# Four of TensorE's banks for the expert tiles, one for the attention's projections, issued behind the tile's first expert step

## The chip, the cores and the metric

The kernel runs on one core of a Trainium2 chip, in fp32. The metric is the device time of one execution in microseconds (us); of several runs the median is given. Everything below is read from one profiled execution of the kernel before and from the run times.

## What is computed

Two layers, each `x = x + s * silu(f)`, where `s` is an attention and `f` a mixture of experts, both applied to the same layer norm of `x` (32 x 256 tokens, 128 features). The change lies in the second layer:

```python
def _L1_attn_ref(x, Wqkv, Wproj, bproj):
    qkv = einsum('bnm,fm->bnf', x, Wqkv).reshape(b, n, 16, 24)
    q, k, v = qkv[..., :8], qkv[..., 8:16], qkv[..., 16:]
    attn = softmax(einsum('bnhd,bngd->bnhg', q, k) / 8)
    out = einsum('bnhg,bngd->bnhd', attn, v).reshape(b, n, -1)
    return einsum('bni,mi->bnm', out, Wproj) + bproj

def _L1_ffn_ref(x, gate_w, gate_b, w1, b1, w2, b2, w3, b3):
    probs = softmax(x @ gate_w.T + gate_b)
    topi = top_k(probs, 2)
    ...
    for e in range(8):
        h = relu(x @ w1[e] + b1[e])
        h = relu(h @ w2[e] + b2[e])
        h = h @ w3[e] + b3[e]
        out = out + cw[..., e:e + 1] * h
```

The attention is over the 16 heads of one token, not over tokens: each token has its own 16 x 16 score matrix.

## The kernel before, in words

Each engine has its own program, written out by hand, and they meet by counting semaphores; an engine works strictly in its written order. Layer 0 comes first (attention, then experts by loops). Then the second layer: 8192 tokens are 64 attention tiles of 128 tokens (index g), and, sorted by their pair of chosen experts, at most 91 expert tiles of 128 rows (index k, `NT2`). Attention tiles 0 to 15 (`G1` = 16) run alone, while GpSimd scatters the rows into the expert order; from g = 16 on every attention tile has two expert steps beside it: `steps(g)` gives k = 2(g - 16) - 1 and 2(g - 16).

Expert step k on TensorE (`expert_step`, all lines are those of the kernel before): `rows_T3(k + 1)` transposes the rows of the next tile (L1378), `out1(k - 1)` makes the last layer of the tile before (L1397, L1398), `hidden2(k)` (L1390) and `hidden1(k + 1)` (L1384) the layers between. ScalarE copies the transpose (L690), applies the relus (L695, L701) and weighs the first expert's output (`weigh_first`, L708); VectorE weighs and adds the second one (`weigh_second`, L1087), which also waits until the scatter of row buffer k - 4 has landed; GpSimd scatters the sum (L557). All of tile k lies in bank 3 + k % 3, so the transpose of tile k waits until tile k - 3 is weighed (semaphore `d_y`).

Attention tile g: TensorE projects q, k and v (`qkv1`, L1414, bank 1 + g % 2); ScalarE copies k and v out of the bank (`copy_kv`, L730); VectorE multiplies q with k straight from the bank (`product`, L1041, 128 x 2048) and sums over the head's 8 columns (`scores`, L1048). In every fourth tile (g % 4 = 0) TensorE does this sum instead (`sum_parts`, L1424; ScalarE copies it, L735; `parts_back`, L1434). VectorE subtracts the maxima (L1053, L1056), ScalarE takes the exponentials (`exps`, L724), VectorE sums them (`denominators`, L1061), GpSimd multiplies them with v (`weigh_v`, L534), and TensorE sums over the heads two tiles later (`sum_heads`, L1458), four tiles into bank 7. Once per four tiles VectorE inverts the denominators (L1074), ScalarE spreads them (L739), TensorE turns them (`inverses_T`, L1466), ScalarE copies them (L743), VectorE multiplies them into bank 7's sums (`heads_out`, L1080), and TensorE projects the result (`project`, L1473, L1474). The first `sum_heads` of the next four tiles waits for `heads_out`, since it writes the same bank.

The order of one tile on each engine stands in the functions `tile1`. TensorE: `qkv1(g + 1)`, `sum_heads`, `sum_parts` (every fourth), first expert step, `parts_back`, `inverses_T`, second expert step, `project`. ScalarE: `copy_kv(g + 1)`, `exps` of the tile before where TensorE summed it, `copy_parts`, first expert step, the copies for the denominators, second expert step, `exps(g)`. VectorE's order:

```python
if g < NTILE:
    product(g)
...
        if g == i * TB + TB + 2 + late(i):
            heads_out(i)
...
    if g < NTILE and not on_pe(g):
        scores(g)
```

with the denominators of the tile before ahead of `heads_out`, and the two `weigh_second` before and behind `scores`.

Of the kernel before, what the change touches and what calls it, by code (L numbers as in the profile page):

```python
# [8 lines left out]
P = 128  # L9
TB = 4  # L10
# [3 lines left out]
H, HD = 16, 8  # L14
# [20 lines left out]
NX2 = 12  # L35
NW2 = 4
G1 = 16
# [40 lines left out]
def two_layers(nc, x, w4, wo, w1b, w2, wqkv, wproj, gate, wl, cols, rows, b2, consts, out):  # L78
# [21 lines left out]
    def on_pe(g):  # L100

        return g < G1 or g % TB == 0
# [24 lines left out]
    with ctx:  # L127
# [245 lines left out]
        def wait_weighed(eng, g):  # L373
# [3 lines left out]
            else:  # L377
                eng.wait_ge(b_avp.sem, b_avp.at(g - G1, 1))

        def tiles(i):  # L380
            return bass.ds(i * TB, TB)

# [195 lines left out]
        def _(act):  # L578
# [108 lines left out]

            def copy_T(k):
                act.wait_ge(d_T.sem, d_T.at(k, 1))
                av_(x2T[k % 2], banks[3 + k % 3][:, 0:P], ACT.Copy).then_inc(d_xT.sem, 1)  # L690

            def relu1(k):
                act.wait_ge(d_h1.sem, d_h1.at(k, 1))
                for e in range(2):
                    r = av_(h1s[k % 2][:, e * P:(e + 1) * P], banks[3 + k % 3][:, (e + 1) * P:(e + 2) * P], ACT.Relu, bias=wab[k % NW2][:, e, 3 * P:3 * P + 1])  # L695
                r.then_inc(d_r1.sem, 1)

            def relu2(k):
                act.wait_ge(d_h2.sem, d_h2.at(k, 1))
                for e in range(2):  # L700
                    r = av_(h2s[k % 2][:, e * P:(e + 1) * P], banks[3 + k % 3][:, (e + 1) * P:(e + 2) * P], ACT.Relu, bias=wab[k % NW2][:, e, 3 * P + 1:3 * P + 2])  # L701
                r.then_inc(d_r2.sem, 1)

            def weigh_first(k):
                act.wait_ge(d_o.sem, d_o.at(k, 1))
                if k >= 2:
                    act.wait_ge(d_y.sem, d_y.at(k, -1))
                av_(ya[k % 2], banks[3 + k % 3][:, P:2 * P], ACT.Copy, scale=x2s[k % NX2][:, P + 1:P + 2]).then_inc(d_ya.sem, 1)  # L708
# [17 lines left out]
            def copy_kv(g):  # L726
                act.wait_ge(b_qkvp.sem, b_qkvp.at(g, 1))
                if g >= TB:
                    wait_weighed(act, g - TB)
                av_(kvs[:, g % TB], banks[1 + g % 2][:, 0:3 * P].rearrange("p (h c) -> p h c", h=H)[:, :, HD:3 * HD], ACT.Copy).then_inc(b_kv.sem, 1)  # L730

            def copy_parts(g):

# [18 lines left out]
                av_(ex, lg, ACT.Exp).then_inc(b_ex.sem, 1)  # L752

            def tile1(g):
                if g + 1 < NTILE:
                    copy_kv(g + 1)
                if 1 <= g <= NTILE and on_pe(g - 1):
                    exps(g - 1)
                if g < NTILE and on_pe(g):
                    copy_parts(g)  # L760
                for k in steps(g)[:1]:
                    expert_step(k)
                for i in range(NB):
# [29 lines left out]
        def _(dve):  # L793
# [242 lines left out]
            def product(g):  # L1036

                dve.wait_ge(b_kv.sem, b_kv.at(g, 1))
                q_b = banks[1 + g % 2][:, 0:3 * P].rearrange("p (h c) -> p h c", h=H)[:, :, 0:HD].unsqueeze(2).to_broadcast([P, H, H, HD])
# [42 lines left out]
            def weigh_second(k):  # L1082

                dve.wait_ge(d_ya.sem, d_ya.at(k, 1))
                if k >= 4:
                    dve.wait_ge(d_sc[k % 4], k // 4 * 16)
                v.scalar_tensor_tensor(y2[k % 4], banks[3 + k % 3][:, 2 * P:3 * P], x2s[k % NX2][:, P + 2:P + 3], ya[k % 2], ALU.mult, ALU.add).then_inc(d_y.sem, 1)  # L1087

            def gate1(i):

# [169 lines left out]
        def _(pe):  # L1260
# [112 lines left out]

            def rows_T3(k):
                pe.wait_ge(d_x[k % NX2], (k // NX2 + 1) * 16)
                if k >= 3:
                    pe.wait_ge(d_y.sem, d_y.at(k, -2))
                nc.tensor.transpose(banks[3 + k % 3][:, 0:P], x2s[k % NX2][:, 0:P], ident[:, :]).then_inc(d_T.sem, 1)  # L1378

            def hidden1(k):  # L1380
                pe.wait_ge(d_w[k % NW2], (k // NW2 + 1) * 32)
                pe.wait_ge(d_xT.sem, d_xT.at(k, 1))
                for e in range(2):
                    r = mm(banks[3 + k % 3][:, (e + 1) * P:(e + 2) * P], wab[k % NW2][:, e, 0:P], x2T[k % 2], start=True, stop=True)  # L1384
                r.then_inc(d_h1.sem, 1)

            def hidden2(k):
                pe.wait_ge(d_r1.sem, d_r1.at(k, 1))
                for e in range(2):
                    r = mm(banks[3 + k % 3][:, (e + 1) * P:(e + 2) * P], wab[k % NW2][:, e, P:2 * P], h1s[k % 2][:, e * P:(e + 1) * P], start=True, stop=True)  # L1390
                r.then_inc(d_h2.sem, 1)

            def out1(k):
                pe.wait_ge(d_r2.sem, d_r2.at(k, 1))
                for e in range(2):
                    dst = banks[3 + k % 3][:, (e + 1) * P:(e + 2) * P]
# [13 lines left out]

            def qkv1(g):
                if g >= 2:
                    pe.wait_ge(b_qk.sem, b_qk.at(g, -1))
                mm(banks[1 + g % 2][:, 0:3 * P], xT_all[:, g // TB, g % TB * P:(g % TB + 1) * P], wqkv_sb[:, :], start=True, stop=True).then_inc(b_qkvp.sem, 1)  # L1414

            def sum_parts(g):

# [57 lines left out]
                last.then_inc(b_s.sem, 1)  # L1475

            def tile1(g):
                if g + 1 < NTILE:
                    qkv1(g + 1)
                for n in summed_in(g):  # L1480
                    sum_heads(n)
# [1 line left out]
                    sum_parts(g)  # L1483
                for k in steps(g)[:1]:
                    expert_step(k)
                if g < NTILE and on_pe(g):
                    parts_back(g)
                for i in range(NB):
# [76 lines left out]
```

## Time and profile before

| | |
|---|---|
| median of 3 runs (lowest to highest) | 1107.83 us (1104.71 to 1109.47) |
| profiled execution | 1106.7 us |
| its span, first to last instruction | 1104.9 us |
| TensorE busy | 905.9 us (82%) |
| VectorE busy | 792.5 us (72%) |
| GpSimd busy | 567.8 us (51%) |
| ScalarE busy | 495.5 us (45%) |
| chain that ended last | TensorE 54%, GpSimd 11%, "issue" 11%, VectorE 9%, DMA 7%, ScalarE 3% |

The shares of busy time are means over stages that differ. The chain is followed back from the last instruction to what released each piece of work. Layer 1 with its experts fills the span from about 700 to 1064 us; its attention tiles without experts lie ahead of that, and the last gates and the output behind it.

### The profile page before, as it was taken

How to read it: one execution, taken by the hardware profiler on the slowest of the kernel's cores; microseconds unless marked ns; L12 is line 12 of the kernel's file. 1: busy time of each engine (PE TensorE's matmuls, PEld its weight loads, DVE VectorE, ACT ScalarE, POOL GpSimd, SP SyncE). 2: the span in 40 equal slices, each digit the busy share in tenths (PEclk: the TensorE clock that was granted, in tenths of full speed). 3: DMA queues.
4: the chain of work that ended last, by engine and by line, in shares of the span. 5: the costliest groups of instructions: out<-in, count | busy, mean ns of one | idle time of the engine just before them, and what ended most of it. 6: DMA issues, size and time to landing. Idle time of an engine off the chain costs nothing.

```text
span 1104.9 us, 21652 instructions
## 1 busy us (share of the span) xinstructions
PE 905.9 (82%) x6507; PEld 787.5 (71%) x6508; DVE 792.5 (72%) x1524; ACT 495.5 (45%) x1439; POOL 567.8 (51%) x397
## 2 busy tenths in 40 slices
PE   0759999799999999954854888699998999988951
PEld 0335555499999999953833777588888888888840
DVE  6737777556666666649758999577777887777865
ACT  1326666443434343424611222355655656655622
POOL 0164555112222222233203888477787788887785
PEclk9889999899999999985556999799999999999975
DMA  9999000001111111124002111345545455545246
GB/s 255 233 222 134 26 26 29 15 26 37 36 36 33 36 31 32 36 67 98 1 0 79 38 43 39 77 116 139 135 132 147 130 139 150 142 128 147 77 116 189
DMA packets 117992, 98.67 MB, mean 89 GB/s; under 512 B 12121, under 2 KB 111333, under 8 KB 117920
## 3 DMA queue, kind: packets, MB, share of 16 engines
q1 hardware_dynamic: 108608, 80.84, 30.9%
q0 software_dynamic: 9312, 16.94, 4.9%
q8 instruction: 36, 0.59, 0.2%
q14 instruction: 36, 0.29, 0.1%
HBM read 65.76 MB, written 34.26 MB: 91 GB/s over the span
## 4 chain that ended last, share of the span: by engine, by line
PE 54%; POOL 11%; issue 11%; DVE 9%; DMA 7%; ACT 3%; SPq 3%; POOLq 0%; DVEq 0%; ACTq 0%
PE bank L1337 12%; PE bank L1348 11%; POOL xs L552 7%; PE bank L1458 5%; PE bank L1291 4%; PE bank L1292 4%; DMA gs<-work 3%; PE bank L1271 3%; DMA xs<-work 2%; PE bank L1398 2%; PE bank L1390 2%; DVE bank L1048 2%; POOL gs L557 2%; PE bank L1384 2%; SPq L420 2%
## 5 line engine op out<-in xcount | busy, mean ns | idle before, releaser
L534 POOL TENSOR_TENSOR work<-work 128x2048 f32<-128x2048 f32 x48 | 195.6, 4075 | 62.4 <-ACT work L724 42.5
L517 POOL DMA_INDIRECT gs<-work x72 | 71.1, 987 | 200.6 <-DVE work L971 196.4
L1458 PEld LDWEIGHTS bank<-ident,work 128*128 128x128 f32 x1024 | 117.7, 144 | 54.3 <-issue 37.1
L1458 PE MATMUL bank<-ident,work 128*128 128x128 f32 x1024 | 126.5, 278 | 29.8 <-DVE work L1080 21.4
L1041 DVE TENSOR_TENSOR work<-bank,work 128x2048 f32<-128x2048 f32 x64 | 146.0, 2282 | 0.2 <-ACT work L730 0.2
L1337 PE MATMUL bank<-work 128*128 128x128 f32 x1152 | 142.1, 277 | 0.0
L1348 PE MATMUL bank<-wts,work 128*128 x1152 | 140.2, 275 | 0.0
L1337 PEld LDWEIGHTS bank<-work 128*128 128x128 f32 x1152 | 136.3, 194 | 0.0
L1348 PEld LDWEIGHTS bank<-wts,work 128*128 128x128 f32 x1152 | 134.2, 192 | 0.0
L552 POOL DMA_INDIRECT xs<-wts,pos_i x64 | 82.9, 1295 | 37.7 <-issue 19.2
L557 POOL DMA_INDIRECT gs<-work x91 | 90.8, 998 | 21.0 <-issue 18.8
L638 ACT ACTIVATE work<-bank 128x128 f32<-128x128 f32 x72 | 20.0, 278 | 154.4 <-PE bank L1329 154.4
L977 DVE TENSOR_SCALAR work<-bank,work 128x128 f32<-128x128 f32 x288 | 80.8, 344 | 6.8 <-PE bank L1337 4.9
L493 POOL DMA_INDIRECT xs<-work x56 | 55.0, 981 | 59.2 <-DVE work L909 45.8
L961 DVE COPY work<-wts 128x1032 f32 x72 | 50.4, 699 | 47.0 <-issue 46.1
L644 ACT ACTIVATE work<-bank,work 128x128 f32<-128x128 f32 x288 | 81.9, 374 | 1.6 <-PE bank L1337 1.4
L1048 DVE TENSOR_REDUCE bank<-work 128x256 f32<-128x2048 f32 x36 | 82.2, 2284 | 0.0
L1291 PE MATMUL bank<-work,wm 128*128 128x512 f32 x128 | 67.2, 607 | 0.0
L1292 PE MATMUL bank<-work,wm 128*128 128x512 f32 x128 | 66.0, 598 | 0.0
L1398 PE MATMUL bank<-work 128*128 128x128 f32 x364 | 65.4, 275 | 0.0
L1087 DVE SCALAR_TENSOR_TENSOR work<-bank,work 128x128 f32<-128x128 f32 x91 | 30.7, 337 | 44.8 <-ACT work L708 34.1
L1414 PE MATMUL bank<-wqkv_sb,s_all 128*128 128x384 f32 x128 | 53.5, 500 | 10.6 <-DVE tab L1218 9.4
(216 smaller groups left out, 1864.4 us busy)
## 6 DMA issues: line engine op xcount, KB each, us to landing
work<-in_wl SPq DMA_DIRECT2D x182, 193.5 KB, 2.6
wts<-gs SPq DMA_DIRECT2D x16, 512.0 KB, 7.0
xs<-work SPq DMA_DIRECT2D x13, 458.5 KB, 13.7
work<-xs SPq DMA_DIRECT2D x91, 65.5 KB, 2.5
xs<-work SPq DMA_DIRECT2D x8, 580.5 KB, 12.7
work<-xs SPq DMA_DIRECT2D x72, 64.5 KB, 1.8
x_all<-in_x SPq DMA_DIRECT2D x8, 512.0 KB, 7.3
out<-x_all SPq DMA_DIRECT2D x16, 256.0 KB, 2.3
```

What stands on the lines that cost most here:

```text
L534: nc.gpsimd.tensor_tensor(av[g % 2].rearrange("p (g h d) -> p g h d", g=H, h=H), a_b, v_b, ALU.mult).then_inc(b_avp.sem, 1)
L552: nc.gpsimd.indirect_dma_start(xs2, bass.IndirectOffsetOnAxis(pos2_i[:, t:t + 1], 0), xrow[:, t, :], None).then_inc(scat2, 16)
L557: nc.gpsimd.indirect_dma_start(gs2, bass.IndirectOffsetOnAxis(x2s[k % NX2][:, P:P + 1].bitcast(i32), 0), y2[k % 4], None, bounds_check=nto ...
L644: r = av_(hs[b][:, c, :], banks[2 + 2 * b][:, c * P:(c + 1) * P], ACT.Relu, bias=wc[b][:, 0, FF + c:FF + c + 1])
L1041: v.tensor_tensor(prod[g % 2].rearrange("p (h g d) -> p h g d", h=H, g=H), q_b, k_b, ALU.mult).then_inc(b_qk.sem, 1)
L1048: link(v.tensor_reduce(score(g), prod[g % 2].rearrange("p (s d) -> p s d", d=HD), X, ALU.add))
L1291: mm(dst, wm[:, m, 0, :], xnT[p][:, :, 1:SEQ + 1], start=True, stop=False)
L1292: mm(dst, wm[:, m, 1, :], xnT[p][:, :, 0:SEQ], start=False, stop=True).then_inc(a_proj.sem, 1)
L1337: last = mm(banks[2 + 2 * b + e][:, c * P:(c + 1) * P], wc[b][:, e, c * P:(c + 1) * P], xsT[b], start=True, stop=True)
L1348: last = mm(banks[6 + b][:, 0:P], hs[b][:, n, :], w2x[:, bass.ds(cl + e, 1), c, :], start=(n == 0), stop=(n == 2 * FC - 1))
L1398: r = mm(dst, h2s[k % 2][:, e * P:(e + 1) * P], wab[k % NW2][:, e, 2 * P:3 * P], start=False, stop=True)
L1458: last = mm(banks[heads_bank(i)][:, t * P:(t + 1) * P], av[n % 2][:, g * P:(g + 1) * P], ident[:, :], is_transpose=True, start=(g == 0), s ...
```

## The change

The expert tiles rotate through banks 2 to 5 instead of 3 to 5, so the transpose of tile k waits for the weighing of tile k - 4. The projections of tiles 16 to 63 use bank 1 alone; tiles 0 to 15 still use banks 1 and 2. With one bank, `qkv1(g)` waits for the product of tile g - 1. From g = 16 on `qkv1(g + 1)` on TensorE and `copy_kv(g + 1)` on ScalarE are issued behind the tile's first expert step instead of at the tile's front. The same replacement of the bank's index is made in all expert functions of TensorE, ScalarE and VectorE; one of each is shown.

```diff
+        def qkv_bank(g):
+            return banks[1 + g % 2 if g < G1 else 1]
...
-                av_(x2T[k % 2], banks[3 + k % 3][:, 0:P], ACT.Copy).then_inc(d_xT.sem, 1)
+                av_(x2T[k % 2], banks[2 + k % 4][:, 0:P], ACT.Copy).then_inc(d_xT.sem, 1)
...
             def tile1(g):
-                if g + 1 < NTILE:
+                if g < G1:
                     copy_kv(g + 1)
...
                 for k in steps(g)[:1]:
                     expert_step(k)
+                if G1 <= g < NTILE - 1:
+                    copy_kv(g + 1)
...
-                q_b = banks[1 + g % 2][:, 0:3 * P].rearrange(...)
+                q_b = qkv_bank(g)[:, 0:3 * P].rearrange(...)
...
-                if k >= 3:
-                    pe.wait_ge(d_y.sem, d_y.at(k, -2))
-                nc.tensor.transpose(banks[3 + k % 3][:, 0:P], x2s[k % NX2][:, 0:P], ident[:, :]).then_inc(d_T.sem, 1)
+                if k >= 4:
+                    pe.wait_ge(d_y.sem, d_y.at(k, -3))
+                nc.tensor.transpose(banks[2 + k % 4][:, 0:P], x2s[k % NX2][:, 0:P], ident[:, :]).then_inc(d_T.sem, 1)
...
             def qkv1(g):
                 if g >= 2:
-                    pe.wait_ge(b_qk.sem, b_qk.at(g, -1))
-                mm(banks[1 + g % 2][:, 0:3 * P], ...)
+                    pe.wait_ge(b_qk.sem, b_qk.at(g, -1 if g < G1 else 0))
+                mm(qkv_bank(g)[:, 0:3 * P], ...)
...
             def tile1(g):
-                if g + 1 < NTILE:
+                if g < G1:
                     qkv1(g + 1)
...
                 for k in steps(g)[:1]:
                     expert_step(k)
+                if G1 <= g < NTILE - 1:
+                    qkv1(g + 1)
                 if g < NTILE and on_pe(g):
                     parts_back(g)
```

TensorE, from the end of the first expert step of a tile with g % 4 = 1 to the start of the next tile (L1466 is `inverses_T`, L1414 the projection, L1458 the sum over heads), before:

```order
L1384 MATMUL bank<-work 128x128 x2
L1466 MATMUL bank<-ident,work 128x128 x4
L1378 MATMUL bank<-ident,work 128x128
L1397 MATMUL bank<-ident,work 128x128
L1398 MATMUL bank<-work 128x128
L1397 MATMUL bank<-ident,work 128x128
L1398 MATMUL bank<-work 128x128
L1390 MATMUL bank<-work 128x128 x2
L1384 MATMUL bank<-work 128x128 x2
L1414 MATMUL bank<-wqkv_sb,s_all 128x384
L1458 MATMUL bank<-ident,work 128x128 x16
```

and with the change, whose lines stand five further down (L1419 is the projection, L1463 the sum over heads):

```order
L1389 MATMUL bank<-work 128x128 x2
L1419 MATMUL bank<-wqkv_sb,s_all 128x384
L1471 MATMUL bank<-ident,work 128x128 x4
L1383 MATMUL bank<-ident,work 128x128
L1402 MATMUL bank<-ident,work 128x128
L1403 MATMUL bank<-work 128x128
L1402 MATMUL bank<-ident,work 128x128
L1403 MATMUL bank<-work 128x128
L1395 MATMUL bank<-work 128x128 x2
L1389 MATMUL bank<-work 128x128 x2
L1463 MATMUL bank<-ident,work 128x128 x16
```

The projection moved from the front of the next tile, ahead of the sum over heads, to the place between the first expert step and `inverses_T`.

ScalarE, from the front of a tile with g % 4 = 0 to the first copy of its second expert step (L730 copies k and v, L735 the summed parts, L739 spreads the inverses), before:

```order
L730 ACTIVATE work<-bank 128x256
L735 ACTIVATE work<-bank 128x256
L690 ACTIVATE work<-bank 128x128
L708 ACTIVATE work<-bank,work 128x128
L701 ACTIVATE work<-bank,work 128x128 x2
L695 ACTIVATE work<-bank,work 128x128 x2
L739 ACTIVATE work<-work 128x512
L690 ACTIVATE work<-bank 128x128
```

and with the change (L733 copies k and v, L738 the parts, L742 spreads the inverses):

```order
L738 ACTIVATE work<-bank 128x256
L693 ACTIVATE work<-bank 128x128
L711 ACTIVATE work<-bank,work 128x128
L704 ACTIVATE work<-bank,work 128x128 x2
L698 ACTIVATE work<-bank,work 128x128 x2
L733 ACTIVATE work<-bank 128x256
L742 ACTIVATE work<-work 128x512
L693 ACTIVATE work<-bank 128x128
```

The copy of k and v moved from the tile's front to the place behind the first step's relu, ahead of the spreading and of the second step's first copy.

## Rows read from the trace of the kernel before

**Rows 1.** Busy time by engine in a stretch of 30 us, TensorE's granted clock (PEclk) behind it

```profile
885.00:915.00 30.00, 28.33 (x231) 25.85 (x231) 23.76 (x29) 18.22 (x60) 24.61 (x13) 1.00 0.53 143
```

**Rows 2.** Waits from 705 to 1055 us: us in total, times, longest

```profile
PE bank L1458 <- DVE work L1080: 18.9, 12, 1.6
...
DVE work L1087 <- DMA gs<-work: 9.9, 12, 2.2
PE bank L1378 <- DVE work L1087: 7.4, 12, 1.1
```

**Rows 3.** Timeline of TensorE in tiles 38 to 42: start, length, what [idle before it, releaser]

```profile
869.63 1.94 PE L1458 MATMUL bank<-ident,work 128*128 128x128 f32 x16 [1.55 <-DVE work L1080]
...
875.11 0.27 PE L1473 MATMUL bank<-ident,cols_sb 128*128 128x128 f32 x1
...
876.44 0.81 PE L1414 MATMUL bank<-wqkv_sb,s_all 128*128 128x384 f32 x2
...
884.94 1.94 PE L1424 MATMUL bank<-ident,work 128*128 128x128 f32 x16
886.72 0.27 PE L1378 MATMUL bank<-ident,work 128*128 128x128 f32 x1
...
888.61 0.29 PE L1378 MATMUL bank<-ident,work 128*128 128x128 f32 x1
...
890.63 0.81 PE L1414 MATMUL bank<-wqkv_sb,s_all 128*128 128x384 f32 x2
891.28 1.91 PE L1458 MATMUL bank<-ident,work 128*128 128x128 f32 x16
893.03 0.27 PE L1378 MATMUL bank<-ident,work 128*128 128x128 f32 x1
...
894.70 0.60 PE L1466 MATMUL bank<-ident,work 128*128 128x128 f32 x4
895.21 0.30 PE L1378 MATMUL bank<-ident,work 128*128 128x128 f32 x1
...
896.91 0.81 PE L1414 MATMUL bank<-wqkv_sb,s_all 128*128 128x384 f32 x2
899.30 1.94 PE L1458 MATMUL bank<-ident,work 128*128 128x128 f32 x16 [1.58 <-DVE work L1080]
```

**Rows 4.** Timeline of VectorE: `heads_out` of tiles 22 and 58

```profile
746.79 0.68 DVE L1080 TENSOR_TENSOR work<-bank,work 128x512 f32<-128x512 f32 x1
...
1020.35 0.68 DVE L1080 TENSOR_TENSOR work<-bank,work 128x512 f32<-128x512 f32 x1
```

**Rows 5.** Timeline of VectorE in tiles 41 and 42

```profile
888.36 2.28 DVE L1041 TENSOR_TENSOR work<-bank,work 128x2048 f32<-128x2048 f32 x1
...
894.99 2.28 DVE L1041 TENSOR_TENSOR work<-bank,work 128x2048 f32<-128x2048 f32 x1
...
898.14 0.42 DVE L1061 TENSOR_REDUCE work<-work 128x16 f32<-128x256 f32 x1 [0.55 <-ACT work L724]
898.48 0.68 DVE L1080 TENSOR_TENSOR work<-bank,work 128x512 f32<-128x512 f32 x1
```

**Rows 6.** Groups by line, ScalarE: the copy of k and v; count, busy us, mean ns

```profile
L730 ACT ACTIVATE work<-bank 128x256 f32<-128x256 f32 x64 | 24.9, 389 | 46.9 <-PE bank L1414 43.2 <-DVE work L1070 2.7
```

**Rows 7.** Timelines of GpSimd and VectorE: a scatter and the weighing that waited

```profile
826.98 1.02 POOL L557 DMA_INDIRECT gs<-work  x1 [0.15 <-issue]
...
831.64 0.35 DVE L1087 SCALAR_TENSOR_TENSOR work<-bank,work 128x128 f32<-128x128 f32 x1 [1.29 <-DMA gs<-work]
```

**Rows 8.** Timelines of TensorE and VectorE where the expert steps begin

```profile
700.96 0.47 PE L1378 MATMUL bank<-ident,work 128*128 128x128 f32 x1 [9.78 <-DMA work<-xs]
...
710.62 2.28 DVE L1041 TENSOR_TENSOR work<-bank,work 128x2048 f32<-128x2048 f32 x1
```

**Rows 9.** Timeline of TensorE: two sums over heads behind long waits

```profile
681.04 1.94 PE L1458 MATMUL bank<-ident,work 128*128 128x128 f32 x16 [2.47 <-DVE work L1080]
...
1061.02 3.68 PE L1458 MATMUL bank<-ident,work 128*128 128x128 f32 x16 [4.58 <-POOL work L534]
```

More of the change, by code:

```diff
@@ L694, in relu1 @@
                 for e in range(2):
-                    r = av_(h1s[k % 2][:, e * P:(e + 1) * P], banks[3 + k % 3][:, (e + 1) * P:(e + 2) * P], ACT.Relu, bias=wab[k % NW2][:, e, 3 * P:3 * P + 1])
+                    r = av_(h1s[k % 2][:, e * P:(e + 1) * P], banks[2 + k % 4][:, (e + 1) * P:(e + 2) * P], ACT.Relu, bias=wab[k % NW2][:, e, 3 * P:3 * P + 1])
                 r.then_inc(d_r1.sem, 1)
@@ L700, in relu2 @@
                 for e in range(2):
-                    r = av_(h2s[k % 2][:, e * P:(e + 1) * P], banks[3 + k % 3][:, (e + 1) * P:(e + 2) * P], ACT.Relu, bias=wab[k % NW2][:, e, 3 * P + 1:3 * P + 2])
+                    r = av_(h2s[k % 2][:, e * P:(e + 1) * P], banks[2 + k % 4][:, (e + 1) * P:(e + 2) * P], ACT.Relu, bias=wab[k % NW2][:, e, 3 * P + 1:3 * P + 2])
                 r.then_inc(d_r2.sem, 1)
@@ L707, in weigh_first @@
                     act.wait_ge(d_y.sem, d_y.at(k, -1))
-                av_(ya[k % 2], banks[3 + k % 3][:, P:2 * P], ACT.Copy, scale=x2s[k % NX2][:, P + 1:P + 2]).then_inc(d_ya.sem, 1)
+                av_(ya[k % 2], banks[2 + k % 4][:, P:2 * P], ACT.Copy, scale=x2s[k % NX2][:, P + 1:P + 2]).then_inc(d_ya.sem, 1)
             def expert_step(k):
@@ L729, in copy_kv @@
                     wait_weighed(act, g - TB)
-                av_(kvs[:, g % TB], banks[1 + g % 2][:, 0:3 * P].rearrange("p (h c) -> p h c", h=H)[:, :, HD:3 * HD], ACT.Copy).then_inc(b_kv.sem, 1)
+                av_(kvs[:, g % TB], qkv_bank(g)[:, 0:3 * P].rearrange("p (h c) -> p h c", h=H)[:, :, HD:3 * HD], ACT.Copy).then_inc(b_kv.sem, 1)
             def copy_parts(g):
@@ L1038, in product @@
                 dve.wait_ge(b_kv.sem, b_kv.at(g, 1))
-                q_b = banks[1 + g % 2][:, 0:3 * P].rearrange("p (h c) -> p h c", h=H)[:, :, 0:HD].unsqueeze(2).to_broadcast([P, H, H, HD])
+                q_b = qkv_bank(g)[:, 0:3 * P].rearrange("p (h c) -> p h c", h=H)[:, :, 0:HD].unsqueeze(2).to_broadcast([P, H, H, HD])
                 k_b = kvs[:, g % TB, :, 0:HD].unsqueeze(1).to_broadcast([P, H, H, HD])
@@ L1086, in weigh_second @@
                     dve.wait_ge(d_sc[k % 4], k // 4 * 16)
-                v.scalar_tensor_tensor(y2[k % 4], banks[3 + k % 3][:, 2 * P:3 * P], x2s[k % NX2][:, P + 2:P + 3], ya[k % 2], ALU.mult, ALU.add).then_inc(d_y.sem, 1)
+                v.scalar_tensor_tensor(y2[k % 4], banks[2 + k % 4][:, 2 * P:3 * P], x2s[k % NX2][:, P + 2:P + 3], ya[k % 2], ALU.mult, ALU.add).then_inc(d_y.sem, 1)
             def gate1(i):
@@ L1383, in hidden1 @@
                 for e in range(2):
-                    r = mm(banks[3 + k % 3][:, (e + 1) * P:(e + 2) * P], wab[k % NW2][:, e, 0:P], x2T[k % 2], start=True, stop=True)
+                    r = mm(banks[2 + k % 4][:, (e + 1) * P:(e + 2) * P], wab[k % NW2][:, e, 0:P], x2T[k % 2], start=True, stop=True)
                 r.then_inc(d_h1.sem, 1)
@@ L1389, in hidden2 @@
                 for e in range(2):
-                    r = mm(banks[3 + k % 3][:, (e + 1) * P:(e + 2) * P], wab[k % NW2][:, e, P:2 * P], h1s[k % 2][:, e * P:(e + 1) * P], start=True, stop=True)
+                    r = mm(banks[2 + k % 4][:, (e + 1) * P:(e + 2) * P], wab[k % NW2][:, e, P:2 * P], h1s[k % 2][:, e * P:(e + 1) * P], start=True, stop=True)
                 r.then_inc(d_h2.sem, 1)
@@ L1395, in out1 @@
                 for e in range(2):
-                    dst = banks[3 + k % 3][:, (e + 1) * P:(e + 2) * P]
+                    dst = banks[2 + k % 4][:, (e + 1) * P:(e + 2) * P]
                     mm(dst, wab[k % NW2][:, e, 3 * P + 2:WL].to_broadcast([P, P]), ident[:, :], is_transpose=True, start=True, stop=False)
@@ L1412, in qkv1 @@
                 if g >= 2:
-                    pe.wait_ge(b_qk.sem, b_qk.at(g, -1))
-                mm(banks[1 + g % 2][:, 0:3 * P], xT_all[:, g // TB, g % TB * P:(g % TB + 1) * P], wqkv_sb[:, :], start=True, stop=True).then_inc(b_qkvp.sem, 1)
+                    pe.wait_ge(b_qk.sem, b_qk.at(g, -1 if g < G1 else 0))
+                mm(qkv_bank(g)[:, 0:3 * P], xT_all[:, g // TB, g % TB * P:(g % TB + 1) * P], wqkv_sb[:, :], start=True, stop=True).then_inc(b_qkvp.sem, 1)
             def sum_parts(g):
```

## Prediction, made before the result was known

> **What bounds the kernel now.** I read the busy shares first, then the waits, then the rows of single groups of tiles. In the stretch with the experts (705 to 1050 us of the span) TensorE is the fullest engine: in 30 us around tiles 40 to 43 it is busy 28.33 us, GpSimd 24.61, VectorE 23.76, and its clock is at its upper level throughout [rows 1]. So the time of this stretch is TensorE's work plus TensorE's waits. The waits view names two that matter: before the sum over heads (L1458), for VectorE's `heads_out` (L1080), 18.9 us in 12 waits, all alike; and before the experts' first transpose (L1378), for the weighing that frees its bank (L1087), 7.4 us in 12. It also shows VectorE waiting for scatters of GpSimd to land, 9.9 us in 12 [rows 2].
>
> The work repeats every four tiles; call them by g mod 4. Tile 0 also sums its scores on TensorE (L1424, L1434), tile 1 turns the denominators (L1466), tile 2 waits for `heads_out` and projects (L1473), tile 3 has nothing extra. From one start to the next, TensorE's blocks last [rows 3]: projection 0.65 (890.63 to 891.28), sum over heads 1.75, expert step 1.67 (893.03 to 894.70), denominators 0.51, score parts 1.78 (884.94 to 886.72), their way back 0.22 (886.72 + 1.67 to 888.61), output projection 1.33. Four tiles are 4 x (0.65 + 1.75 + 2 x 1.67) + 0.51 + 1.78 + 0.22 + 1.33 = 26.80 us. From `heads_out` of tile 22 to that of tile 58 nine groups take 273.56 us, 30.40 each [rows 4]: 3.6 us of waits per group. The quiet group shown takes 29.67 (869.63 to 899.30); 1.74 of it (896.91 + 0.65 to 899.30) is the wait for `heads_out`, the other 1.13 small waits, mostly between a tile's two expert steps [rows 3].
>
> **The change part by part.** *Four banks.* The transpose of step k now waits for the weighing of k - 4 instead of k - 3. In a tile's second step that was the last thing VectorE did in this tile; now it is the one before the long score reduction, some 3 us earlier. These waits go. The same holds where a late scatter held the weighing up, as far as only the bank carried it to TensorE.
>
> *One bank for the projections.* A projection now waits for the product of the tile before it. In the rows tile 41's product ends at 888.36 + 2.28 = 890.64 [rows 5], and the next projection's new place would be at about 893.03 + 1.67 - 0.65 = 894.05 [rows 3]: the wait costs nothing. The Trainium skill (Perfetto Trace Analysis, Optimizing Tensor Performance) says that independent matmul groups should rotate through different PSUM banks, so that the evacuation of one overlaps the matmuls of the next. By that rule alone the experts' 7.4 us would be gained, 1100.4, and the projections would pay for losing their second bank; by the rows they don't pay for the bank, but for the place.
>
> *The projection between the two steps.* TensorE's 0.65 us fills the place where the second step waited for ScalarE's relu of the first; so I take all of the 1.13 and of the larger waits as gone. But in tile 2 the projection used to run inside the wait for `heads_out`, where it was free. It now runs behind, as plain work: the wait grows by 0.65 at least, to 2.39.
>
> *The copy and the product behind it.* The projection of the next tile ends 0.81 us after its start [rows 3], ScalarE copies keys and values in 0.39 [rows 6], and about 0.08 lies between engines: VectorE's product can start 1.28 us after the projection, that is 1.67 + 1.28 = 2.95 after the first step's start. In tile 0 it started 888.36 - 886.72 = 1.64 after it [rows 3, 5]. So it is 1.31 later against that step, and 0.66 later in the order of the work, since the step itself lost a projection ahead of it. In tiles 2 and 3 the delay falls into VectorE's wait for ScalarE's exponentials and costs nothing; that cover is thin, and when it is gone the next product carries the rest. In tile 0 it does not vanish: from this product VectorE works without a pause to `heads_out`. Product to product 894.99 - 888.36 = 6.63; on to `heads_out` 898.48 - 894.99 = 3.49, less the 0.55 in which it waited for the exponentials, 2.94; from there to TensorE's sum 0.82 [rows 3, 5].
>
> So the loop of a group closes like this, from one sum of tile 2 to the next. TensorE: tile 2 is 1.75 + 1.67 + 0.65 + 1.67 + 1.33 = 7.07, tile 3 is 5.74, tile 0 up to its projection 1.75 + 1.78 + 1.67 = 5.20, together 18.01; then 1.28 + 6.63 + 2.94 + 0.82 = 11.67. The group takes **29.68 us**, with TensorE idle 2.88 in one piece. That is the quiet group's 29.67 again: what the small waits give is taken by the longer wait. Only the difference to the mean of 30.40 is left, 9 x 0.72 = **6.5 us**.
>
> *Late scatters.* In tile 1 a wait for a scatter now lies on VectorE's chain. In the row shown the weighing at 831.64 waited 1.29 us for a scatter issued at 826.98: it would have started 3.37 after the issue, and did so 4.66 after [rows 7]. The weighing now comes 1.31 later and the scatter 0.65, so 4.03 are allowed, and 0.63 is left. Three of the twelve waits stand in tile 1, this is the middle one: 3 x 0.63 = **1.9 us** back. In tiles 2 and 3 such waits have cover, since the product there now waits for its copy anyway.
>
> *The start.* TensorE stands 9.78 us before its first expert transpose, for a DMA [rows 8]. Projection 17 and its product were done ahead of that; they now come after it. VectorE gets behind by a product 2.28, a denominator 0.42 and an inverse of about 0.5 and by the copy's 1.3, less the 0.6 it idled: 3.9 us against its product at 710.62 [rows 8]. It costs between nothing (covered by TensorE) and 3.9; VectorE has about half a microsecond of idle time per tile to give, over four tiles: I take **2.0**. *The end* hangs on GpSimd's last weighings one after another, of which the first follows tile 60's scores: between 0 and the projection's 0.65 later, I take 0.2. `qkv1(16)` waits for one product more, in a stretch that ends in those 9.78 us: nothing.
>
> The sum: -6.5 + 1.9 + 2.0 + 0.2 = **-2.4 us**. The profiled execution took 1106.7 us, 1.1 under the median of the runs; against the median of 1107.83 I predict **1105.4 us**.
>
> **The rivals.** *All waits go and the product is not late* (chance 0.15). If the copy finds ScalarE earlier than I think, the wait for `heads_out` is the 2.39 through ScalarE's exponentials: a group is 26.80 + 2.39 = 29.19, the gain 9 x 1.21 = 10.9, and the sum -8.7: 1099.1. For it: VectorE's chain exceeds the other one by only half a microsecond. Against it: the chain's rows follow each other without a gap.
>
> *Slower: late scatters rule VectorE's chain* (0.12). If in every group the scatter lands so late that the whole 1.29 comes through at the weighing of tile 1, nine groups lose 11.6, the start its 3.9: -6.5 + 11.6 + 3.9 + 0.2 = +9.2, 1117.0. It decides from a landing of 4.0 us after the issue on; most land without a wait today, within 3.4.
>
> *Slower: the clock falls in the longer wait* (0.04). After a wait of 2.47 us the sum over heads still took 1.94 us, the length at 2.4 GHz; after one of 4.58 it took 3.68, the length at 1.2 GHz [rows 9]. If 2.9 us are on the wrong side, the sum and the step behind it take about 3.4 more in ten groups: 1139. The Trainium skill (TensorE: Matmul & The Clock Gate, HAM oscillation) warns of just that, a loop in which every wait sends the clock down again. Rows 9 put the border above 2.47.
>
> *The change moves the waits only* (0.12). The banks are free but the same weighings, held by scatters and ScalarE, come late elsewhere: the group stays at 30.40, start and end cost 2.2: 1110.0.
>
> **How the numbers follow.** My case has 0.57, with its own range from 1101 (no late scatter, nothing lost at the start) to 1109.5. The range of **1098 to 1114** leaves out the clock, most of the late scatters' case and the lower edge of the first rival. About 0.5% (5.5 us) is what a measurement here can tell from no change. Faster by more: the first rival and 0.08 of my own case, 0.23. Slower by more: the scatters, the clock, less the scatters' mild half-cases, 0.14. Same: 0.63.
>
> **What would show it.** Right: no more waits of L1378 for the weighing; the wait before the sum over heads at about 2.7 us in the waits view, where it stood at 1.6; `heads_out` every 29.7 us; the product of tile 1 starting right behind the copy; VectorE no longer waiting for the exponentials ahead of `heads_out`. Wrong: a wait before that sum that stays near 1.6 (first rival), groups over 30.4 with waits for scatters in tile 1, or the sum over heads at twice its length.

## The result and the profile after

| | before | with the change |
|---|---|---|
| median of 4 runs (lowest to highest), us | 1107.46 (1104.71 to 1109.47) | 1114.37 (1114.09 to 1115.39) |
| profiled span, us | 1104.9 | 1112.8 |
| TensorE busy, us | 905.9 | 910.0 |
| mean granted clock of TensorE | 0.914 | 0.900 |

The ratio is 1.0066 with a 95% interval of [1.0047, 1.0086]: slower, where 1105.4 us was predicted, and just outside the range of 1098 to 1114. The waits from 705 to 1060 us of the changed kernel (us in total, times, longest), whose lines stand five further down than before (L1463 is the sum over heads, L1383 the experts' transpose, L1092 the weighing, L1085 `heads_out`, L1046 the product, L733 the copy of k and v):

```profile
DVE work L1046 <- ACT work L733: 47.0, 34, 14.2
...
PE bank L1463 <- DVE work L1085: 33.9, 12, 4.5
...
DVE work L1092 <- DMA gs<-work: 7.5, 11, 1.3
```

The wait of L1383 for the weighing is gone, as predicted (7.4 us in 12 before [rows 2]). VectorE's product waits 47.0 us for the later copy of k and v, where it waited 0.2 us in all before. The wait before the sum over heads went from 18.9 us to 33.9. Here are the sums that carry it, from TensorE's timeline of the changed kernel (start, length, in brackets the idle time ahead and its releaser):

```profile
749.93 2.65 PE L1463 MATMUL bank<-ident,work 128*128 128x128 f32 x16 [2.23 <-DVE work L1085]
781.16 3.14 PE L1463 MATMUL bank<-ident,work 128*128 128x128 f32 x16 [2.67 <-DVE work L1085]
812.40 3.60 PE L1463 MATMUL bank<-ident,work 128*128 128x128 f32 x16 [2.66 <-DVE work L1085]
843.65 3.35 PE L1463 MATMUL bank<-ident,work 128*128 128x128 f32 x16 [2.67 <-DVE work L1085]
874.65 1.94 PE L1463 MATMUL bank<-ident,work 128*128 128x128 f32 x16 [2.67 <-DVE work L1085]
904.23 3.32 PE L1463 MATMUL bank<-ident,work 128*128 128x128 f32 x16 [2.66 <-DVE work L1085]
935.48 3.51 PE L1463 MATMUL bank<-ident,work 128*128 128x128 f32 x16 [2.67 <-DVE work L1085]
966.64 3.30 PE L1463 MATMUL bank<-ident,work 128*128 128x128 f32 x16 [2.67 <-DVE work L1085]
997.58 1.94 PE L1463 MATMUL bank<-ident,work 128*128 128x128 f32 x16 [2.66 <-DVE work L1085]
1027.17 3.38 PE L1463 MATMUL bank<-ident,work 128*128 128x128 f32 x16 [2.66 <-DVE work L1085]
```

Read length and bracket together. The wait is the same 2.66 to 2.67 us in nine of the ten rows. The same 16 transposes take 1.94 us twice and 2.65 to 3.60 us eight times; before, they took 1.94 behind every such wait of these groups, as in the two of [rows 3]. From start to start a group takes 29.58 (874.65 to 904.23) and 29.59 us (997.58 to 1027.17) behind the two short sums, and 30.94 to 31.26 behind the others. The granted clock (last but two) says what the difference is; the first number of a row is its stretch, the second TensorE's busy time:

```profile
811.00:842.00 31.00, 28.58 (x226) 27.17 (x226) 23.61 (x30) 18.30 (x60) 24.12 (x12) 0.94 0.49 135
...
842.00:846.00 4.00, 2.35 (x11) 2.38 (x12) 3.39 (x6) 0.02 (x1) 3.69 (x3) 0.64 0.48 137
846.00:850.00 4.00, 4.00 (x32) 3.69 (x31) 2.10 (x5) 2.29 (x8) 3.53 (x3) 0.93 0.11 23
850.00:858.00 8.00, 8.00 (x71) 7.69 (x71) 7.21 (x8) 5.44 (x18) 5.47 (x4) 1.00 0.55 156
```

Around the sum at 843.65 the mean is 0.64, a mixture of the upper level (1.00, 2.4 GHz) and the lower (1.2 GHz). From 850 on it is 1.00 again. So the clock falls to the lower level around the end of the wait; the sum runs mostly there and takes 1.41 us more (3.35 against 1.94). The step behind this sum has its usual length again, 1.66 us (846.84 to 848.50). So it has behind three more of the eight long sums; behind the other four it takes 1.93 to 2.65 us, the longest of them behind the shortest sum (2.65 us, at 749.93). Sum and step together take 4.80 to 5.11 us where the clock falls and 3.44 where it holds.

**Where the time went.** `heads_out` of tile 22 starts at 749.10 where it started at 746.79: 2.3 us are lost at the start. The nine groups to tile 58 (749.10 to 1026.34) take 277.24 us against 273.56 [rows 4]: 3.7 more. The rest, one slow group more and the end, loses 1.9. Together 7.9, the difference of the spans. Seven of the nine groups hold a fall and take (277.24 - 29.58 - 29.59) / 7 = 31.15 on average, 1.57 over the two others; with the fall at 1027.17 eight falls make about 12.6 us. By this estimate the change would have been about 4.7 us faster without them in this execution.

### The profile page after: what moved, and what is told of

Its sections match the earlier page's. It is cut to its first block, busy times and chain, and to the rows that moved or that the text cites. A ratio compares the mean times of both kernels' runs of the same rounds, so it can differ in the third digit from the quotient of the medians.

```text
span 1112.8 us, 21651 instructions
## 1 busy us (share of the span) xinstructions
PE 910.0 (82%) x6507; PEld 803.2 (72%) x6508; DVE 794.0 (71%) x1524; ACT 495.5 (45%) x1439; POOL 568.9 (51%) x397
## 3 DMA queue, kind: packets, MB, share of 16 engines
q1 hardware_dynamic: 108608, 80.84, 30.3%
## 4 chain that ended last, share of the span: by engine, by line
PE 56%; DVE 16%; POOL 10%; issue 6%; DMA 4%; SPq 3%; ACT 3%; POOLq 0%; DVEq 0%; ACTq 0%
PE bank L1342 12%; PE bank L1353 11%; POOL xs L555 7%; PE bank L1463 6%; DVE work L1046 4%; PE bank L1296 4%; PE bank L1297 4%; PE bank L1276 3%; DVE bank L1053 2%; PE bank L1403 2%; DMA xs<-work 2%; PE bank L1395 2%; PE bank L1389 2%; SPq L423 2%; PE bank L1429 2%
## 5 line engine op out<-in xcount | busy, mean ns | idle before, releaser
L1046 DVE TENSOR_TENSOR work<-bank,work 128x2048 f32<-128x2048 f32 x64 | 146.4, 2288 | 47.5 <-ACT work L733 47.5
L1463 PE MATMUL bank<-ident,work 128*128 128x128 f32 x1024 | 140.5, 297 | 40.4 <-DVE work L1085 33.9
L1463 PEld LDWEIGHTS bank<-ident,work 128*128 128x128 f32 x1024 | 130.3, 156 | 48.3 <-issue 37.9
L1419 PE MATMUL bank<-wqkv_sb,s_all 128*128 128x384 f32 x128 | 54.5, 508 | 12.7 <-DVE tab L1223 9.4
L1092 DVE SCALAR_TENSOR_TENSOR work<-bank,work 128x128 f32<-128x128 f32 x91 | 30.5, 335 | 44.5 <-ACT work L711 36.8
```

The costliest lines, as they stand in the source:

```text
L1463: last = mm(banks[heads_bank(i)][:, t * P:(t + 1) * P], av[n % 2][:, g * P:(g + 1) * P], ident[:, :], is_transpose=True, start=(g == 0), s ...
```

## The experiments

The part of the program ahead of the change does not take the same time in every profiled execution: the first sum over heads, at tile 3, stands between 608.75 (the change) and 616.15 us. So times are compared by the ratio of the medians, and profiles by the length of the nine groups between `heads_out` of tiles 22 and 58, with the falls counted in the sums that open them. The medians come from more executions than the one that was profiled, so the two columns need not agree to the microsecond.

| kernel | ratio to before, 95% interval | nine groups, us (mean) | falls | a group without / with a fall, us |
|---|---|---|---|---|
| before | | 273.56 (30.40) | 0 | 29.7 to 31.6 |
| the change | 1.0066 [1.0047, 1.0086] | 277.24 (30.80) | 7 | 29.6 / 31.2 |
| e1, waits filled | 0.9963 [0.995, 0.9975] | 265.73 (29.53) | 0 | 29.5 |
| e10, before, waits filled | 1.0028 [1.0013, 1.0043] | 274.22 (30.47) | 0 | 29.6 to 31.5 |
| e3, banks only | 1.0004 [0.9988, 1.0019] | 272.49 (30.28) | 0 | 30.15, once 31.28 |
| e4, place only | 1.0106 [1.0089, 1.0123] | 278.51 (30.95) | 3 | 30.3, once 31.2 / 31.9 |
| e9, tile 2 behind | 1.0025 [1.0012, 1.0037] | 276.00 (30.67) | 1 | 30.5 / 32.0 |
| e2, tile 2 in front | 1.0024 [1.0008, 1.004] | 270.61 (30.07) | 4 | 29.3 / 31.0 |
| e11, the same, filled | 0.9986 [0.9971, 1.0002] | 265.14 (29.46) | 0 | 29.3, late 30.2 |
| e5, tiles 0 and 2 in front | 1.0042 [1.0025, 1.0059] | 275.49 (30.61) | 0 | 30.6 |
| e12, the same, filled | 1.006 [1.0043, 1.0076] | 278.57 (30.95) | 1, elsewhere | 30.6, late 31.3 / 33.1 |
| e6, sums over heads in two banks, projections in front | 1.0041 [1.0027, 1.0055] | 275.59 (30.62) | 0 | 30.0 to 31.4 |
| e7, the same, projections behind | 1.0065 [1.0048, 1.0082] | 274.55 (30.51) | 0 | 29.9 to 31.5 |

The nine groups are not the whole loss or gain. From the experts' first transpose to `heads_out` of tile 22 the kernel before takes 45.8 us (700.96 to 746.79), and e3, e5, e6, e9, e10 and e12, which all keep the projection of tile 0 in front, 45.1 to 46.0. The change and e1 take 49.1, e2, e4, e7 and e11 48.7 to 52.0. So a version with that projection behind the first step starts with some 3 us or more lost, which its groups must bring in first. In e2 it is 6.2 us, with two falls of the clock among them, against 3.0 us that its nine groups gain: it is not faster than before although its groups are shorter.

### The wait filled with work

The theory: the change costs what the clock costs, and nothing else is wrong with it. The rival: the later product makes the group long. The experiment adds 16 transposes of the identity, written to bank 0, which is free there, in the place where TensorE waits for `heads_out`; they compute nothing that is used.

```diff
+                    if n >= G1 + TB:
+                        pe.wait_ge(b_rdT.sem, b_rdT.at(i - 1, 1))
+                        for _ in range(16):
+                            nc.tensor.transpose(banks[0][:, 0:P], ident[:, :], ident[:, :])
                     pe.wait_ge(b_oT.sem, b_oT.at(i if i > 2 else i - 1, 0))
```

> The change, with 16 transposes of the identity into bank 0, which is free there, put on TensorE into its wait ahead of the first sum over heads of four tiles. Clock theory (in the change the wait of 2.7 us lets TensorE's clock fall, and the sum behind it takes 3.3 us instead of 1.9, about 1.5 us in eight groups): the sum takes 1.9 everywhere, heads_out comes every 29.6 to 29.7 us, 1102 to 1104 us in all. Rival (the groups are longer because the product and VectorE's chain behind it are late; the clock is only a sign of the wait): nothing changes, 1113 to 1116.

Measured: 1106.62 us (before in the same comparison 1110.25), ratio 0.9963. The 1102 to 1104 us put down for the clock theory would be 0.995 to 0.997 of the 1107.46 that they were reckoned from. TensorE's timeline of this kernel (L1464 is the added work, L1467 the sum) and its clock, with the end of the second expert step (L1389) ahead of the filling:

```profile
840.09 0.61 PE L1389 MATMUL bank<-work 128*128 128x128 f32 x4
840.78 1.97 PE L1464 MATMUL bank<-ident 128*128 128x128 f32 x16
843.27 1.97 PE L1467 MATMUL bank<-ident,work 128*128 128x128 f32 x16 [0.52 <-DVE work L1085]
...
872.79 1.97 PE L1467 MATMUL bank<-ident,work 128*128 128x128 f32 x16 [0.51 <-DVE work L1085]
```

```profile
842.00:872.00 30.00, 29.39 (x248) 27.70 (x247) 24.01 (x31) 18.34 (x60) 24.58 (x13) 1.00 0.55 146
```

The sum takes 1.97 us behind every filled wait, all nine groups take 29.52 or 29.53, and the clock stays at its upper level. The kernel does more work and is 1% faster than the change by the two ratios, and faster than before. The time from the end of the second step to the sum has hardly changed (2.57 us, from 840.09 + 0.61 to 843.27, against 2.67), so the groups became shorter through what stands behind the wait: the sum of 1.97 us in place of 2.65 to 3.60, and the step behind it, at a clock that no longer falls.

The control puts 8 such transposes into the same wait of the kernel before:

> A control: 8 idle transposes of the identity into bank 0 in the same wait of the kernel before, where the clock does not fall in the groups. If such filling helps only through the clock, nothing is gained here: ratio 0.998 to 1.003, sums over heads at 1.94 to 1.97 as without it. If it helps in some other way, the ratio is under 0.996 here too.

Ratio 1.0028, groups 30.47 on average against 30.40, sums at 1.97. With half the filling of e1 nothing is gained where the clock did not fall, as expected of a help that comes through the clock.

### Each half of the change alone

`e3_banks_only` keeps the four expert banks and the one bank for projections, and leaves the projections in front; `e4_move_only` moves them behind the first step and keeps the old banks.

```diff
e3_banks_only, against the change:
+        def front(g):
+            return g < G1 or g % TB in (0, 1, 2, 3)
...
-                if g < G1:
+                if g < NTILE - 1 and front(g):
                     qkv1(g + 1)
...
-                if G1 <= g < NTILE - 1:
+                if g < NTILE - 1 and not front(g):
                     qkv1(g + 1)
e4_move_only, against the change:
-banks[2 + k % 4]
+banks[3 + k % 3]
...
-            return banks[1 + g % 2 if g < G1 else 1]
+            return banks[1 + g % 2]
```

(`copy_kv` on ScalarE goes with `qkv1`, and the waits of `rows_T3` and `qkv1` with the banks.)

> The change's banks alone: four for the experts, one for the projections, which stay at the tile's front with their copies, and wait there for the product of their tile. Theory: the waits of the experts' transpose for the weighing go, the wait for heads_out stays at 1.6 shown, the clock stays up, the start costs nothing; groups of 29.4 to 29.8 us, 1101 to 1104. Rival (the waits only move, the bank is not what they hang on): groups of 30.4, 1106 to 1109. Rival (one bank for the projections costs): TensorE waits about 0.4 us for the product in one tile of four and 0.2 in another, which is 3 to 7 us if nothing covers it: 1108 to 1112.

> The change's move alone: the old banks (three for the experts, two for the projections), projection and copy behind the first expert step. Clock theory: the wait for heads_out is 2.7 shown as in the change and the clock falls in most groups, 1113 to 1117; the transposes wait less than before, since 0.65 us of projection stand ahead of the second step's. If the banks carried much: 3 to 5 us above the change, 1117 to 1119.

The banks alone give 1.0004, no difference that can be told: 30.15 us in a regular group. The first theory of e3 fell. The waits of the transpose for the weighing are gone and the wait for `heads_out` in a regular group is 1.2 us instead of 1.6, but the time is not shorter; the ratio does not choose between the two rivals. The place alone gives 1.0106, the slowest kernel of all, and above both figures that were put down: its wait is 2.23 us, not 2.7, and the clock falls in three of the nine groups, not in most. From the experts' first transpose to `heads_out` of tile 22 it takes 52.0 us (705.54 to 757.58). Its timeline of TensorE shows the bank waits of L1383, and the same wait of 2.23 us with and without a fall:

```profile
786.25 0.30 PE L1383 MATMUL bank<-ident,work 128*128 128x128 f32 x1 [0.43 <-DVE work L1092]
790.34 3.53 PE L1463 MATMUL bank<-ident,work 128*128 128x128 f32 x16 [2.23 <-DVE work L1085]
...
822.25 1.94 PE L1463 MATMUL bank<-ident,work 128*128 128x128 f32 x16 [2.23 <-DVE work L1085]
```

Where the clock holds, a regular group takes 30.15 us with the banks alone, 30.3 with the place alone and 29.6 with both.

### Which projection brings the long wait

`e2_front2` returns the projection of tile 2 (and its copy) to the front, where it ran inside the wait; `e9_tile2_behind` does the reverse, with only that one behind.

```diff
+        def front(g):
+            return g < G1 or g % TB in (2,)
...
-                if g < G1:
+                if g < NTILE - 1 and front(g):
                     qkv1(g + 1)
...
-                if G1 <= g < NTILE - 1:
+                if g < NTILE - 1 and not front(g):
                     qkv1(g + 1)
```

(`(0, 1, 3)` in e9.)

> The change, with the projection and the copy of k and v at the tile's front again in every fourth tile alone, the one that waits for heads_out, so that the projection runs inside that wait again. Clock theory: the wait shown falls by 0.65 to about 2.0 us, the clock stays up, heads_out every 29.6 to 29.7 us, 1102 to 1104. If the clock falls after 2.0 us as well: 1113 to 1115. Rival (VectorE's late chain): the chain starts in another tile and stays, 1113 to 1116.

> The change with only tile 2's projection behind the first step; in tiles 0, 1 and 3 it stands at the front. Then VectorE's chain to heads_out starts early as before, and the wait grows only by the 0.65 us of the projection that no longer runs in it: 2.2 to 2.4 us in one piece. If the clock falls in waits of this size too, some sums over heads take 3 us and more, and the ratio is 1.001 to 1.007. If only the later product made the wait long enough, all sums stay at 1.94, groups at 29.6 to 30.2: ratio 0.993 to 1.000.

In e2 the wait is cut in two pieces, 1.32 us ahead of the projection (L1422) and 0.43 behind it, and the clock still fell in four of the nine groups (TensorE's timeline):

```profile
785.82 0.91 PE L1422 MATMUL bank<-wqkv_sb,s_all 128*128 128x384 f32 x2 [1.32 <-DVE work L1049]
787.16 1.94 PE L1466 MATMUL bank<-ident,work 128*128 128x128 f32 x16 [0.43 <-DVE work L1088]
...
846.09 0.91 PE L1422 MATMUL bank<-wqkv_sb,s_all 128*128 128x384 f32 x2 [1.32 <-DVE work L1049]
847.43 3.44 PE L1466 MATMUL bank<-ident,work 128*128 128x128 f32 x16 [0.43 <-DVE work L1088]
```

The Trainium skill (TensorE: Matmul & The Clock Gate, A second HAM failure mode: psum-queue depth-cycling) tells of a kernel in which short idle times between groups of matmuls make the clock swing between its two levels. The trace agrees: the two rows above have the same pieces of waiting, and one sum takes 1.94, the other 3.44.

None of e2's theories came as put down. The clock fell, but 1.0024 lies between the 0.995 to 0.997 that 1102 to 1104 us would be and the 1.005 to 1.007 of 1113 to 1115, since a group where the clock holds became shorter, 29.31 us.

In e9 the wait is one piece of 2.16 to 2.17 us; eleven sums show it, and one of them is long (TensorE's timeline):

```profile
962.92 3.47 PE L1466 MATMUL bank<-ident,work 128*128 128x128 f32 x16 [2.16 <-DVE work L1088]
994.95 1.94 PE L1466 MATMUL bank<-ident,work 128*128 128x128 f32 x16 [2.16 <-DVE work L1088]
```

The ratio of 1.0025 lies in the interval that was put down for a clock that falls here too, and some of that is luck: one fall gives 1.5 us, and the rest comes from groups without a fall, which take 30.50 us, longer than expected for either theory. VectorE's timeline shows what makes them longer (L1069 sums the exponentials, L1088 is `heads_out`):

```profile
900.77 0.42 DVE L1069 TENSOR_REDUCE work<-work 128x16 f32<-128x256 f32 x1 [0.65 <-ACT work L730]
901.11 0.68 DVE L1088 TENSOR_TENSOR work<-bank,work 128x512 f32<-128x512 f32 x1
```

VectorE waits again for ScalarE's exponentials ahead of `heads_out`, which in the changed kernel it does not. From the product of tile 1 to `heads_out` pass 10.22 us (890.89 to 901.11), against 9.48 in a group of the changed kernel without a fall (893.92 to 903.40).

### Shorter waits, and no wait for `heads_out`

If the wait for `heads_out` is the cost, shortening it must pay. `e5_front02` returns the projections of tiles 0 and 2 to the front (`(0, 2)` in the diff above), so that the product of tile 1 should start earlier; e11 and e12 put 12 idle transposes ahead of the projection in tile 2, as in e1, into e2 and e5.

> The change with the projections of tiles 0 and 2 back at the front, tiles 1 and 3 behind the first step. The product of tile 1 starts earlier by the projection's 0.66 us, so the wait in tile 2 (1.32 before the projection and 0.43 before the sum with tile 2 alone at the front) should shrink by up to 0.66, and the clock should fall less often or not at all. If the length of the wait decides: groups of 28.7 to 29.3 us with sums of 1.94, ratio 0.990 to 0.996. If small waits between the steps come back in tile 0, as with all projections at the front: 29.5 to 30.2, ratio 0.997 to 1.002.

> The change with tile 2's projection at the front, and 12 idle transposes ahead of it, in the wait. Without filling the groups were 29.31 us where the clock held and 30.97 where it fell. If the clock is all that this version lost, every group takes 29.3, sums over heads 1.94 to 2.0: ratio 0.992 to 0.997, a little better than the change with filling alone (0.9963). If the two-piece wait cannot be covered from its first piece, some sums stay over 3 us and the ratio is near 1.002.

> The same 12 idle transposes with the projections of tiles 0 and 2 at the front. If the wait is shorter there than the filling (some 1.3 us), the transposes delay the group by the difference, up to 0.6 us: 29.0 to 29.6, ratio 0.992 to 0.998. Faster than the same version without filling only if the clock falls in that one.

e11 keeps the clock in all groups. Seven of them take 29.3 us; the last two 29.8 and 30.2. Its ratio of 0.9986, above the 0.992 to 0.997 put down, leaves open whether it is faster than before; e1 has the lowest ratio of all, with an interval that overlaps e11's. e5 has no falls in its groups, but they take 30.6 us, against 29.31 in e2 where the clock holds. Both theories of its expectation missed; the second had named tile 0, with groups of 29.5 to 30.2. VectorE's timeline shows where the time goes, first in tile 0, then at the product of tile 2:

```profile
855.35 0.25 DVE L1095 SCALAR_TENSOR_TENSOR work<-bank,work 128x128 f32<-128x128 f32 x1
860.13 0.35 DVE L1095 SCALAR_TENSOR_TENSOR work<-bank,work 128x128 f32<-128x128 f32 x1 [4.54 <-ACT work L714]
...
867.35 2.29 DVE L1049 TENSOR_TENSOR work<-bank,work 128x2048 f32<-128x2048 f32 x1 [0.25 <-ACT work L736]
```

VectorE waits 4.54 us for the weighing of tile 0's first step (2.49 in the changed kernel, at 862.78), since that step now runs on TensorE behind a projection which, with one bank, itself has to wait for the product of tile 0 (TensorE's timeline):

```profile
854.48 0.91 PE L1422 MATMUL bank<-wqkv_sb,s_all 128*128 128x384 f32 x2 [1.13 <-DVE work L1049]
```

The product of tile 1 stands behind this weighing in VectorE's order. It waits for the weighing instead of for its copy, and starts 20.58 us after `heads_out` (839.82 to 860.40) where it started 20.10 after it in a group of the changed kernel without a fall (873.82 to 893.92). That is 0.48 of the 1.02 us by which a group is longer. The rest lies between this product and the next `heads_out`, 10.01 us against 9.48, where the product of tile 2 waits 0.25 us for its copy. e12 missed its expectation too: its groups are the 30.6 of e5 until a fall late in the row, and the filling gains nothing where no clock was lost.

The last pair takes the wait away at its cause. From the fifth group on the sums over heads rotate through banks 2 and 7, so that the next sum need not wait for `heads_out`; the experts go back to banks 3 to 5, the projections keep bank 1 (in front in e6, behind the first step in e7).

```diff
against the change:
         def heads_bank(i):
+            if i >= G1 // TB:
+                return 2 if i % 2 == 0 else 7
...
-                    pe.wait_ge(b_oT.sem, b_oT.at(i if i > 2 else i - 1, 0))
+                    pe.wait_ge(b_oT.sem, b_oT.at(i if i == 3 else i - 1, 0))
...
-banks[2 + k % 4]
+banks[3 + k % 3]
```

> The wait for heads_out is taken away at its cause: from the fifth group on the sums over heads rotate through banks 2 and 7, the experts go back to three banks, the projections keep one bank and stand at the tile's front as before. If the wait for heads_out is what every version pays (1.7 to 2.9 us a group, and the clock behind it where it is one long piece), it is gone from the waits, no sum over heads takes over 2.1 us, and a group falls from 30.4 to 27.9 to 28.8: ratio 0.980 to 0.988. Rival: VectorE's chain from product to product sets the group, so the same time appears as waits for the product or the weighing: 29.5 to 30.2 per group, ratio 0.995 to 1.000.

> The same banks for the sums over heads, with the projections where the change puts them, behind the first expert step. If the place behind the step is bad only because it lengthens the wait for heads_out, it does no harm here: 27.5 to 28.5 us per group, ratio 0.975 to 0.985, a little faster than with the projections at the front. If the place itself is bad (products late, scores late for GpSimd), this is slower than the version with the projections at the front, by 0.3% or more.

The wait is gone, and so are the falls, but not the time: 1.0041 and 1.0065. Waits of e7 from 705 to 1060 us, L1385 being the experts' transpose and L1094 the weighing:

```profile
PEld bank L1385 <- issue: 52.8, 55, 4.2
PE bank L1385 <- DVE work L1094: 33.7, 48, 3.6
```

Where the change waits 33.9 us for `heads_out`, e7 waits 33.7 us for the bank of the expert tile. In e6 it is 20.7 us in 20 waits, of which this one stands in tile 2, between its two steps (TensorE's timeline; L1388 is the transpose, L1097 the weighing), and VectorE waits in tile 0 as in e5 (its timeline):

```profile
937.85 0.30 PE L1388 MATMUL bank<-ident,work 128*128 128x128 f32 x1 [1.52 <-DVE work L1097]
```

```profile
952.90 0.35 DVE L1097 SCALAR_TENSOR_TENSOR work<-bank,work 128x128 f32<-128x128 f32 x1 [3.52 <-ACT work L716]
```

The rival that was put down for e6 held in its mechanism, not in its figures (30.6 us a group rather than 29.5 to 30.2, and 1.0041 rather than 0.995 to 1.000): the wait for `heads_out` is where TensorE meets VectorE's chain, and if that meeting place is taken away, they meet at the next bank. The first theory of e7 fell; its second asked for 0.3% over e6, and the ratios differ by 0.24% with overlapping intervals, while e7's groups are no longer than e6's (30.51 against 30.62) and its start is (49.9 us against 46.0). Both kernels have only three expert banks. What a version with both the fourth expert bank and a second bank for the sums would do was not tried.

## Why the prediction was wrong

*The banks.* Right: no wait of L1383 for the weighing is left. That the rotation alone does not give its 7.4 us is right too: e3 gives nothing measurable.

*The loop of a group.* Right where the clock holds: 29.68 us were predicted, and the two groups without a fall take 29.58 and 29.59. The wait stands at 2.67 us, predicted at about 2.7. The term "9 x 0.72 = 6.5 us" measures 9 x (30.40 - 29.585) = 7.3 by those two groups, and 273.56 - 265.73 = 7.8 in e1, where every group is of this kind.

*Late scatters.* The 1.9 us did not come. VectorE's eleven waits for scatters total 7.5 us; nine of them stand directly behind `heads_out`, in tile 2, where they don't delay the sum.

*The start.* 2.0 us predicted, 2.3 measured; counted from the experts' first transpose, which came 1.0 us earlier (699.95 against 700.96), it is 3.3, within the 0 to 3.9 that were thought possible. Little of it is the clock: the first sum that waits there takes 3.10 us behind 4.49, but e11, where it takes 1.94, still loses 2.9.

*The clock: the step that failed.* "Rows 9 put the border above 2.47", with a chance of 0.04. One sum that ran at full length behind 2.47 us [rows 9] was read as a border under which nothing happens. In the changed kernel the clock fell behind waits of 2.66 and 2.67 us in seven of nine cases, in e4 behind 2.23 in three of the nine that open a group, in e9 behind 2.16 to 2.17 in one of eleven. Between 2.16 and 2.67 us no length parts the two outcomes: waits of the same length end in both ways, and one row cannot say how often. What decides which way a single wait ends stays open here.

The trace of the kernel before also held a nearer row for the forecast's 2.88 us than the 4.58 it used. In layer 0 TensorE waits 2.77 us, and behind that the same eight matmuls that took 1.06 us take 2.08 (TensorE's timeline, then its clock in the stretches before and after):

```profile
207.80 1.06 PE L1271 MATMUL bank<-wo_sb,work 128*128 128x128 f32 x8
211.63 0.66 PE L1266 MATMUL bank<-ident,work 128*128 128x128 f32 x4 [2.77 <-DVE work L935]
213.06 2.08 PE L1271 MATMUL bank<-wo_sb,work 128*128 128x128 f32 x8 [0.78 <-DVE work L942]
```

```profile
180.00:208.80 28.80, 28.80 (x119) 16.68 (x118) 19.91 (x34) 17.47 (x25) 7.96 (x8) 1.00 0.03 10
...
212.50:222.80 10.30, 6.65 (x29) 6.09 (x30) 3.93 (x6) 2.30 (x7) 1.26 (x1) 0.50 0.17 39
```

The clock fell from 1.00 to 0.50 there, with a second wait of 0.78 us in between. With rows at 2.47 (held) and 2.77 (fell), a wait that grows from 1.6 to 2.9 us was no rarity. The Trainium skill (TensorE: Matmul & The Clock Gate, HAM oscillation), which the rival cited, describes a loop whose every turn brings a wait, there for a DMA, and with it the fall. The trace agrees in seven of nine groups, at waits of 2.66 and 2.67 us.

*The price of that rival* was mis-sized the other way: "about 3.4 more in ten groups" measures 1.57 in eight. It priced the sum and the whole step behind it at the lower level, and the clock is back before the step ends (0.93 from 846 to 850): behind four of the eight sums the step has its usual length. So neither the rival's 1139 nor the forecast's 1105.4 came: about 4.7 us faster without the falls, 12.6 us for them, 7.9 slower in the profiled execution.

## What to carry to other kernels

A reordering that gathers several small waits of TensorE into one long one can lose what it gains, although the sum of the waits is the same: look at the length of the longest piece, look through the whole trace for waits of that length and what the clock did behind them, and where no row shows many harmless ones, treat the fall of the clock as an open question, not as a rarity. Work that nobody needs, put into that wait, is a cheap test for it, and here a remedy (0.9963 against before). And a wait that ends last is not yet the cause of the loop's length: in e6 and e7, with three expert banks, taking it away only moved it to the next place at which the same two engines meet.

## What was not expected of the hardware

- Waits of equal length end at both levels of the clock: of nine waits of 2.66 and 2.67 us seven were followed by a long sum; of the eleven of 2.16 to 2.17 in e9, one.
- A fall is short and cheap each time (1.57 us on a group, mostly on the sum of 1.94), and adds up: the mean granted clock over the whole program went from 0.914 to 0.900.
- Cutting the wait in two with a projection between the pieces (1.32 and 0.43 us in e2) did not keep the clock up; 16 transposes filling the single wait of e1 but for 0.5 us did, in all nine groups.
- e12 has one long sum, at 980.24 (3.16 us), behind a projection that had waited 1.98 us for a product: the falls are not bound to this one place.
